# An attention kernel whose last column pairs get an order of work of their own

## What was changed

From the middle of pair 14 on, the loop's body is left and the rest is written out for each engine.

- Scores: the `run_sm` of column 31 follow those of column 30 at once, ahead of the `run_st` of column 30. For columns 30 and 31 the maxima are kept in bank 7 in place of bank 5. Three of the last eight units of `run_st` (`IN_SM`) use the banks of `run_sm`, before it was two of the last four.
- Sums of columns 29 and 30 are taken by TensorE from the probabilities directly, with twice the matmuls, in place of `add_keys` on GpSimd.
- The last pair's residual is loaded into `xt`, x's own tile, once GpSimd has read that for the last time, and the output is built and stored there.
- The output jobs of columns 26 to 31, those of three pairs, run in the part that is written out; the last two columns have tiles of their own for the gated output and its high and low parts, in memory of `xn` and `stage`. The six matmuls whose result isn't used (L1482) are gone.
- The shift rows of column 31 are sent by SyncE in place of ScalarE's queue.
- In the loop, the load of the last group of stacked queries is issued ahead of the store of an output. The pads between tiles change.

The diff is cut; the new semaphores, the early `return` of each loop body at the last pair, and pads are among what is left out.

```diff
@@ -116,11 +116,8 @@
         bv_row = sb("bv_row", [P, HD])
         consts_col = sb("consts_col", [P, 6])
         keep = sb("keep", [P, NQ, I])
-        w_hi = {n: sb(f"w_hi_{n}", [P, NC, HD], F32R) for n in "vo"}
-        w_lo = {n: sb(f"w_lo_{n}", [P, NC, HD], F32R) for n in "vo"}
-        sb("pad_w", [P, 32])
-        w_hi.update({n: sb(f"w_hi_{n}", [P, NC, HD], F32R) for n in "qkg"})
-        w_lo.update({n: sb(f"w_lo_{n}", [P, NC, HD], F32R) for n in "qkg"})
...
@@ -177,7 +173,15 @@
         xt = sb("xt", [P, NQ, 2, C])
+        xn_at = nc.sbuf_base
         xn = sb("xn", [P, NQ * 2, C])
+        og_last = nc.alloc_sbuf_tensor_at("og_last", [P, NM, S], F32, offset=xn_at)
+        ogt_last = [nc.alloc_sbuf_tensor_at(f"og_last{i}", [P, NM, S], F32R, offset=stage_at + i * STAGE_BYTES)
+                    for i in range(2)]
+        ogt_even = [nc.alloc_sbuf_tensor_at(f"og_even{i}", [P, NM, S], F32R,
+                                            offset=stage_at + 2 * STAGE_BYTES + i * NM * S * 4) for i in range(2)]
...
@@ -200,13 +204,20 @@
         sm_psum = psum[:, 2:4, :]
         o_psum = psum[:, 4, :]
         sum_psum = psum[:, 5, 0:P]
-        neg_max = psum[:, 5, P:P + NQ * NH].rearrange("p (q h) -> p q h", q=NQ)
+        def neg_max(c):
+            return psum[:, 7 if c >= LAST - 1 else 5, P:P + NQ * NH].rearrange("p (q h) -> p q h", q=NQ)
         last_sums = (psum[:, 5, 0:S], psum[:, 0, 0:S])
         last_o = (psum[:, 4, 0:S], psum[:, 3, 0:S])
         last_out = (psum[:, 1, 0:C], psum[:, 2, 0:C])
         job_psum = [psum[:, bank, :] for bank in (6, 7, 0, 1, 2, 3)]
+        IN_SM = ((LAST - 1, 3), (LAST, 1), (LAST, 3))
...
@@ -453,13 +473,17 @@
                     stack("q", pair + 1, 1 - par, 2)
                 if left >= 1:
                     stack("k", pair + 1, 1 - par, 3)
+                if left >= 1 and not first:
+                    stack("q", pair + 1, 1 - par, 3)
                 if pair >= 2:
                     store_out(pair - 2, par)
-                if left >= 1 and not first:
-                    stack("q", pair + 1, 1 - par, 3)
                 load_rsum(even, 0)
                 if left >= 4:
                     load_x(pair + 4)
+                if left == 1:
+                    sp.wait_ge(s_affine, 2 * PAIRS - 3)
+                    sp.dma_start(xt[:, :, :, :], x_cols[:, :, 2 * PAIRS - 2:2 * PAIRS, :]).then_inc(s_xres_last, 16)
                 load_residual(pair, half, par)
                 if left >= 2:
...
@@ -467,12 +491,19 @@
                     stack("q", pair + 2, par, 1)
             over_pairs(sp, body)
+            load_rsum(LAST - 2, 1)
+            sp.wait_ge(s_shift, LAST + 1)
+            for r in range(2):
+                sp.dma_start(qs[1][SHIFT_ROW + r:SHIFT_ROW + r + 1, :, S:2 * S].bitcast(F32),
+                             shift[NH * r:NH * (r + 1), :].bitcast(F32)).then_inc(s_shift_row, 16)
+            load_rsum(LAST - 1, 0)
+            store_out(PAIRS - 3, 1)
             store_out(PAIRS - 2, 0)
             sp.wait_ge(s_drained["out"], 2 * PAIRS - 1)
-            sp.dma_start(out_cols[:, :, 2 * PAIRS - 2, :], xb[:, 1, :, 0, :]).then_inc(s_stored[1], 16)
+            sp.dma_start(out_cols[:, :, 2 * PAIRS - 2, :], xt[:, :, 0, :]).then_inc(s_stored[1], 16)
             for q in range(NQ):
                 sp.wait_ge(s_last_drained, q + 1)
-                sp.dma_start(out_cols[:, q, 2 * PAIRS - 1, :], xb[:, 1, q, 1, :]).then_inc(s_stored[1], 16)
+                sp.dma_start(out_cols[:, q, 2 * PAIRS - 1, :], xt[:, q, 1, :]).then_inc(s_stored[1], 16)
             sp.wait_ge(s_stored[0], 16 * (PAIRS // 2))
...
@@ -595,7 +626,10 @@
                 if c > 0:
                     pool.wait_ge(s_og_lo, c)
-                pool.wait_ge(s_rsum_loaded, 16 * (c + 1))
+                if c == LAST - 1:
+                    pool.wait_ge(s_rsum_last, 16)
+                else:
+                    pool.wait_ge(s_rsum_loaded, 16 * (c + 1))
                 pool.wait_ge(s_og_raw, c + 1)
                 nc.gpsimd.tensor_tensor(og[:, :, :], og_raw[:, :, :], rsum_all[:, b], ALU.mult).then_inc(s_og, 1)
...
@@ -640,18 +676,34 @@
                 if left >= 3:
                     scale_x(pair + 3)
                     shift_x(pair + 3)
-                if left >= 1:
-                    add_keys(odd, 0)
-                    add_keys(odd, 1)
+                if left == 1:
+                    return
+                add_keys(odd, 0)
+                add_keys(odd, 1)
                 add_bo(pair, half, par)
                 normalise(even, 0)
+            def last_lo(m):
+                pool.wait_ge(s_last_hi, 1 + m)
+                nc.gpsimd.tensor_tensor(ogt_last[1][:, m, :], og_last[:, m, :], ogt_last[0][:, m, :].bitcast(F32), ALU.subtract)\
+                         .then_inc(s_last_lo, 1)
             over_pairs(pool, body)
-            og_lo(LAST - 1, 0)
-            for m in range(NM):
-                pool.wait_ge(s_og_hi, LAST + 1 + m)
-                nc.gpsimd.tensor_tensor(ogt[1][1][:, m, :], og_raw[:, m, :], ogt[1][0][:, m, :].bitcast(F32), ALU.subtract)\
-                         .then_inc(s_og_lo, 1)
+            normalise(LAST - 3, 0)
+            og_lo(LAST - 3, 0)
+            add_bo(PAIRS - 2, (PAIRS - 2) // 2, 0)
+            pool.wait_ge(s_xres_last, 16)
+            rows = xt[:, :, :, :].rearrange("p q i c -> p (q i) c")
+            nc.gpsimd.tensor_tensor(rows, rows, bo_row[:, :].unsqueeze(1).to_broadcast([P, NQ * 2, C]), ALU.add).then_inc(s_xb, 1)
+            normalise(LAST - 2, 1)
+            og_lo(LAST - 2, 1)
+            normalise(LAST - 1, 0)
+            last_lo(0)
+            pool.wait_ge(s_og_hi, LAST)
+            nc.gpsimd.tensor_tensor(ogt_even[1][:, :, :], og[:, :, :], ogt_even[0][:, :, :].bitcast(F32), ALU.subtract)\
+                     .then_inc(s_og_lo, 1)
+            last_lo(1)
         @block.scalar
...
@@ -687,9 +739,10 @@
                 if unit == 0 and c > 0:
                     act.wait_ge(s_o, c)
                     act.wait_ge(s_sums, c)
-                    act.wait_ge(s_key_sums, 2 * c)
-                scores = sm_psum if c == LAST and unit % 2 else st_psum
+                    if c < LAST - 1:
+                        act.wait_ge(s_key_sums, 2 * c)
+                scores = sm_psum if (c, unit) in IN_SM else st_psum
                 nc.scalar.activation(probs[:, unit // 2, unit % 2, :, :].rearrange("p g q -> p (g q)"),
                                      scores.rearrange("p b n -> p (b n)"), ACT.Exp).then_inc(s_exp, 1)
...
+            og_hi(LAST - 3, 0)
+            exps(LAST - 1, 0)
+            store_rsum(LAST - 2, 1)
+            exps(LAST - 1, 1)
+            exps(LAST - 1, 2)
+            exps(LAST - 1, 3)
+            exps(LAST, 0)
+            store_rsum(LAST - 1, 0)
+            exps(LAST, 1)
+            act.wait_ge(s_filled["out"], 2 * PAIRS - 4)
+            og_hi(LAST - 2, 1)
+            exps(LAST, 2)
+            exps(LAST, 3)
+            last_hi(0)
+            act.wait_ge(s_og, LAST)
+            nc.scalar.activation(ogt_even[0][:, :, :], og[:, :, :], ACT.Copy).then_inc(s_og_hi, 1)
+            last_hi(1)
...
@@ -940,16 +1013,16 @@
                 for h in range(2):
                     dve.wait_ge(s_sm[h], 4 * c + unit + 1)
-                    nc.vector.tensor_reduce(neg_max[:, :, unit + 4 * h], sm_psum[:, h, :].rearrange("p (q k) -> p q k", q=NQ),
+                    nc.vector.tensor_reduce(neg_max(c)[:, :, unit + 4 * h], sm_psum[:, h, :].rearrange("p (q k) -> p q k", q=NQ),
                                             X, ALU.max, negate=True).then_inc(s_max[h], 1)
             def split_shift(c):
                 for h in range(2):
                     dve.wait_ge(s_max[h], 4 * c + 4)
-                nc.vector.tensor_copy(max_parts[:, :, 0:NH], neg_max).then_inc(s_max_hi, 1)
+                nc.vector.tensor_copy(max_parts[:, :, 0:NH], neg_max(c)).then_inc(s_max_hi, 1)
                 dve.wait_ge(s_max_hi, c + 1)
-                nc.vector.tensor_tensor(max_parts[:, :, NH:2 * NH], neg_max, max_parts[:, :, 0:NH].bitcast(F32), ALU.subtract)\
+                nc.vector.tensor_tensor(max_parts[:, :, NH:2 * NH], neg_max(c), max_parts[:, :, 0:NH].bitcast(F32), ALU.subtract)\
                          .then_inc(s_max_lo, 1)
                 if c > 0:
...
@@ -995,7 +1068,7 @@
                     dve.wait_ge(s_filled["out"], 2 * pair + number + 1)
                     dve.wait_ge(s_xb, pair + 1)
                     for q in range(NQ):
-                        dst = xb[:, par, q, number, :]
+                        dst = xt[:, q, number, :] if pair == PAIRS - 1 else xb[:, par, q, number, :]
                         mask_col = keep[:, q, 2 * pair + number:2 * pair + number + 1]
                         last = nc.vector.scalar_tensor_tensor(dst, psb[:, q * C:(q + 1) * C], mask_col, dst,
...
@@ -1106,6 +1181,25 @@
                     row_aggregate(pair + 3)
             over_pairs(dve, body)
```

(173 more changed lines are left out.)

3 lines of the change are left out of this document (removed).

## What the kernel has to compute

```python
x = x + msa(_gn(x))                       # _gn: group norm, 32 groups, statistics over all of x
def msa(m):                               # m: (1, s=256, i=256, c=256), h = 8 heads of d = 32
    m_norm = layernorm(m) * ln_w + ln_b
    q, k, v = (to_heads(m_norm @ w.T) for w in (wq, wk, wv))    # (b, i, h, s, d), times the mask
    gate = sigmoid(to_heads(m_norm @ wg.T + bg))
    logits = einsum('bihqd,bihkd->bihqk', q, k) / sqrt(d)       # masked pairs: -1e9
    attn = softmax(logits, axis=-1)                             # over 256 keys
    o = einsum('bihqk,bihkd->bihqd', attn, v) * gate * mask
    return o @ wo.T + bo
```

## The kernel as it stood

| what | value |
|---|---|
| median of 3 runs | 734.01 us |
| profiled execution, its own time | 737.19 us |
| its span on the slowest core (core 6) | 735.6 us |
| spans of the eight cores | 724.5 to 735.6 us |
| PE busy over the span | 587.3 us (80%) |
| PE busy in 660 to 680 us | 19.84 of 20.00 us |
| PE busy in 690 to 700 us, granted clock | 7.75 of 10.00 us, 1.00 |
| PE busy in 700 to 710 us, granted clock | 8.92 of 10.00 us, 0.66 |
| PE busy in 720 to 736 us, granted clock | 6.37 of 16.00 us, 0.67 |

### Profiler output for the unedited kernel

One profiled execution on the slowest core, in us unless ns is written; L12 is line 12 of the kernel. 1 busy time (PEld: TensorE's weight loads), 2 busy tenths in 40 slices (PEclk: granted clock), 3 DMA queues, 4 the chain that ended last, 5 costly groups with the idle time before them and its releaser, 6 DMA issues.

```text
span 735.6 us, 16471 instructions; the slowest of 8 cores (724.5 to 735.6 us)
## 1 busy us (share of the span) xinstructions
PE 587.3 (80%) x5085; PEld 505.6 (69%) x5085; DVE 554.7 (75%) x1130; ACT 244.1 (33%) x323; POOL 442.4 (60%) x444
## 2 busy tenths in 40 slices
PE   0184556445448888899999999999999999999894
PEld 0184546444448677788878879888888788798674
DVE  4877677777765665797887878878888888788663
ACT  0000121000002333455444545454454455455341
POOL 2131222121114656888889888988888899876653
PEclk9999999999999998999999999999999999999987
DMA  8999999999933683767768668678686687686622
GB/s 274 338 342 332 329 335 336 342 331 339 346 124 83 152 185 109 182 165 206 163 182 212 156 194 203 169 211 198 163 227 159 171 207 176 174 205 148 172 74 79
DMA packets 66922, 156.23 MB, mean 212 GB/s; under 512 B 10515, under 2 KB 19322, under 8 KB 58634
## 3 DMA queue, kind: packets, MB, share of 16 engines
q1 hardware_dynamic: 60134, 151.26, 71.4%
q10 hardware_dynamic: 6416, 3.33, 1.7%
q0 software_dynamic: 288, 0.59, 0.3%
HBM read 93.82 MB, written 10.47 MB: 142 GB/s over the span
## 4 chain that ended last, share of the span: by engine, by line
PE 30%; SPq 25%; DMA 23%; issue 6%; DVE 5%; POOL 5%; ACT 4%; ACTq 0%; DVEq 0%; POOLq 0%
DMA xs<-x_groups 16%; SPq L329 12%; SPq L354 9%; PE psum L1266 9%; PE psum L1328 5%; POOL key_sums L612 4%; PE psum L1305 4%; PE psum L1287 3%; DMA qs<-stage_q 3%; ACT probs L693 3%; PE psum L1277 3%; PE psum L1362 2%; DVE gn_stats L858 2%; PE psum L1344 2%; DMA xb<-x_own 1%
## 5 line engine op out<-in xcount | busy, mean ns | idle before, releaser
L858 DVE BATCH_NORM_STATS2 gn_stats<-xs 128x6 f32<-128x512 f32 x256 | 158.1, 681 | 56.6 <-DMA xs<-x_groups 56.3
L943 DVE TENSOR_REDUCE psum<-psum 128x2 f32<-128x512 f32 x256 | 164.8, 689 | 44.7 <-PE psum L1305 42.6
L612 POOL TENSOR_TENSOR key_sums<-probs 128x1024 f32<-128x1024 f32 x62 | 148.0, 2389 | 37.4 <-ACT probs L693 37.1
L693 ACT ACTIVATE probs<-psum 128x1024 f32<-128x1024 f32 x128 | 131.1, 1025 | 93.8 <-PE psum L1328 93.6
L1180 PE MATMUL psum<-tile_dev,mean_weight 128*128 128x8 f32 x128 | 36.4, 358 | 79.2 <-POOL tile_square L530 79.2
L1328 PE MATMUL psum<-qs,ks 99*128 99x256 f32 x512 | 84.2, 287 | 9.2 <-ACT probs L693 6.1
L1180 PEld LDWEIGHTS psum<-tile_dev,mean_weight 128*128 128x128 f32 x128 | 32.8, 317 | 83.7 <-issue 83.7
L1305 PE MATMUL psum<-ks,qs 97*128 97x256 f32 x512 | 85.7, 287 | 4.3 <-DMA ks<-stage_k 2.5
L528 POOL TENSOR_SCALAR tile_dev<-gn_stats,gn_pilot 128x8 f32<-128x8 f32 x64 | 19.8, 309 | 110.6 <-DVE gn_stats L858 97.4
L1305 PEld LDWEIGHTS psum<-ks,qs 97*128 97x128 f32 x512 | 74.7, 191 | 13.3 <-issue 8.0
L1328 PEld LDWEIGHTS psum<-qs,ks 99*128 99x128 f32 x512 | 70.9, 193 | 12.9 <-issue 12.4
(11 more groups left out here) (182 smaller groups left out, 1353.9 us busy)
## 6 DMA issues: line engine op xcount, KB each, us to landing
xs<-x_groups SPq DMA_DIRECT2D x64, 1024.0 KB, 29.1
qs<-stage_q SPq DMA_DIRECT2D x180, 128.0 KB, 2.7
ks<-stage_k SPq DMA_DIRECT2D x180, 128.0 KB, 2.6
xt<-x_own SPq DMA_DIRECT2D x16, 512.0 KB, 4.5
xb<-x_own SPq DMA_DIRECT2D x16, 512.0 KB, 5.4
rsum_all<-rsum_rows SPq DMA_DIRECT2D x31, 256.0 KB, 3.0
out<-xb SPq DMA_DIRECT2D x15, 512.0 KB, 4.6
rsum_rows<-rsum ACTq DMA_DIRECT2D x31, 64.0 KB, 2.4
```

Of the source, the lines that this page charges most:

```text
L612: nc.gpsimd.tensor_tensor(key_sums[:, m, :, :], probs[:, m, 0, :, :], probs[:, m, 1, :, :], ALU.add)\
L693: nc.scalar.activation(probs[:, unit // 2, unit % 2, :, :].rearrange("p g q -> p (g q)"), scores.rearrange("p b n -> p (b n)"), ACT.Exp).t ...
L858: last = nc.vector.bn_stats(gn_stats[:, j, n, :], xs[:, j % STAT_BUFFERS, n * STAT_CHUNK:(n + 1) * STAT_CHUNK])
L943: nc.vector.tensor_reduce(neg_max[:, :, unit + 4 * h], sm_psum[:, h, :].rearrange("p (q k) -> p q k", q=NQ), X, ALU.max, negate=True).then ...
```

## On the chip

Change in run time: -1.2%.

The kernel takes 723.6 us (median of 4 runs, 722.85 to 724.39) against 733.21 us before (median of 4, 731.19 to 734.11). The ratio is 0.9875 with a 95% interval of 0.9852 to 0.9898, so about 9.2 us (1.25% of 733.21) are gone. The spans of the eight cores in the profiled execution are 715.7 to 722.2 us; before they were 724.5 to 735.6 us.

The account below looks back on a forecast made before the run. It took waits in the last 50 us to set the pace, TensorE having almost no gaps in the loop. Gains of 6 + 5 less 3 took 8 to 9 us off 734.01 us: 725.3 us, range 721.0 to 730.0 us.

Parts of the forecast that it names:

- the wait for the last residual: Tail: GpSimd stands 7.53 us for the late-loaded residual, TensorE 6.74 us; loading it early into x's tile gains 6 us.
- the forecast of what comes next: Tail, residual wait gone: column 30's sums through DRAM stay, ending about when TensorE's last weighted sums do.
- In the loop TensorE has almost no gaps, so the change can act only in the last 50 us: Loop and tail: no gain expected in the loop; waits set the pace only in the last 50 us.
- the scores of column 31 run ahead: Tail: column 31's scores and maxima fill ScalarE's 5.10 us wait in column 30's exchange of maxima; 4 to 6 us gained.
- some 3 us of costs: Tail: some 2 us for direct sums and three more VectorE output drains, 1 us or so for TensorE's clock.
- gaps that bring TensorE's clock down: Near the end: a cost of 1 us or so, set against the gains.
- The way to the other side: Loop: SyncE's new queue order or moved tiles cost 12 us over 15 pairs, ending at 738 us; chance of slower 0.03.

## Review

### Why the sum was right and two of its terms were not

The time forecast was 725.3 us, and 723.6 us was measured; of the reasons behind it one held, one was too large, and one was missing.

**The main cause: the wait for the last residual.** Held. The forecast said that GpSimd stands 7.53 us for the last pair's residual because its load is issued late, that this holds back the normalisation of column 30 and with it TensorE for 6.74 us, and that an early load into x's tile wins 6 us, until the sums' own way through DRAM ends the wait. With the early residual alone the kernel took 0.993 of the time before (0.990 to 0.996), 5.2 us less; the stretch after the loop's last gate job fell from 54.8 to 48.6 us, mean of eight cores. This is over half of the 9.2 us. The trace of that kernel shows the sums' store and load (3.14 and 3.18 us) at the place of the residual on the chain that ended last, so the forecast of what comes next held as well.

One half of the reason given for the late load was too strong: that it stood behind the load of the sums in SyncE's queue. In core 6 before, the residual's buffer in `xb` came free only when the store of pair 13, issued at 709.57 us, had landed at 712.38 us. The place in the queue cost the 2.1 us from there to 714.50 us (2.1 to 4.4 us in the eight cores); the rest of the delay was the buffer. It is x's own tile that allows the load at 684.48 us in the whole change (core 0). A kernel with only the two loads swapped was not run; by these rows its residual would have landed some 2 us earlier, and so it would have gained some 2 us in place of 5 (an estimate). The Trainium skill, on the page "DMA: Bandwidth & Descriptors", section "Anatomy of one DMA — SWDGE (gpsimd) path", says that DMA engines don't wait on semaphores and any such wait happens on the issuing sequencer before dispatch. The trace agrees in this kernel's hardware queue: the residual was issued at 714.50 us, right after the load of the sums at 713.89 us, and that one had waited for the sums' store, which landed at 713.77 us.

**The step that missed: "In the loop TensorE has almost no gaps, so the change can act only in the last 50 us."** It was read from 20 us of one core (19.84 us busy). One edit lies in the loop, the load of the last group of stacked queries ahead of the store of an output; I named it only as a way to lose time. In the kernel before, this load was issued behind the store's 512 KB. The store itself waited for nothing in the loop, but with the store ahead of it the load was issued 0.95 us after the last load of k in place of 0.18 us, and landed 1.2 us later. Some 0.8 us of the 1.2 us are the later issue; whether the rest is the store's data was not tested. ScalarE had to wait for that load before it could write the next staged q, 10.5 us in sum per core. With the order alone changed the wait fell to 1.0 us, the loop from 445.3 to 441.7 us (444.1 us with the old order on the same chip as the latter), and the kernel took 0.9967 of the time before (0.9943 to 0.999), 2.4 us less; with the order alone put back in the whole change the wait returned to 10.1 us and the loop to 445.7 us. There the order also acts in the tail: TensorE stood 1.8 us per core for that load in the part written out, and not at all with the new order. In 415 us of the loop TensorE stood 10.7 us before and 8.9 us after, which a window of 20 us with 0.16 us of gaps didn't show.

**The term that was too large: the scores of column 31 run ahead.** Forecast were 4 to 6 us, less some 3 us of costs, so 2 to 3 us net, together with two sets of banks and direct sums. All of the change that is neither residual nor queue order measured 0.9 us on one chip (732.23 against 733.1 us, both with the old queue order) and 0.5 ± 0.6 us on cores 0 to 3 of another (720.1 against 720.6 us, both with the new one), while the tail in the traces is shorter by 2.4 us there (46.6 against 49.0 us). So it is worth between nothing and some 2 us, and the lower end of the forecast isn't quite ruled out. The forecast read the 5.10 us in which ScalarE stood as time to be won. But the exchange of column 30's maxima stays, and what fills the gap also delays what follows: from the shift to the first exponentials it is now 5.98 us in place of 4.05 us. TensorE takes its instructions in order, has three units of column 31's first scores ahead of column 30's second in place of one, and starts the latter without a wait. Part of this comes back at the end, where column 31's exponentials have their maxima early: in the two profiled slowest cores the last exponentials end 29.8 us after the start of the part written out (710.00 - 680.16) in place of 32.2 us (717.63 - 685.40). Some of it goes again behind the last weighted sums, where the output jobs of columns 28 and 29 now run: from there to the end it is 10.1 us, against 9.0 us with the early residual alone (means of eight cores). And one of the costs had the wrong sign: 1 us was set against the gain for gaps that bring TensorE's clock down, but in the tail TensorE was at half of full speed for 15.5 us before, 8.1 us with the early residual alone and 3.7 us with the whole change, again means of eight cores. How the banks, the direct sums and the scores share in the rest was not taken apart.

So 6 + 2.5 + 0 was forecast for residual, scores and loop, and 5.2, between nothing and 2, and 2.4 to 3.1 us were measured. The missing term made up for the one that was too large; the good total owes something to that.

**The way to the other side**, that the queue's new order or the moved tiles cost 0.8 us in each of 15 pairs, did not come: the order wins time, and with the order put back and the tiles moved the loop takes 445.7 us against 445.3 us before.

### What to carry to other kernels

Ask for every transfer not only when its data is needed but what holds it back: a buffer that comes free late, a wait ahead of it in the queue, or only another transfer ahead of it. Here one load of a residual, held back by its buffer and by the sums' wait, and one of stacked queries behind a store of 512 KB made up over 7 of some 8 to 9 us. When a gap of an engine is filled with later work, count what the filling pushes back on the in-order engine that does it, and credit only the part of the gap that the chain to the end sees. And a diff's smallest edit, if it stands in the loop, is multiplied by the loop: here two lines moved were worth 2.4 us, and all of the rescheduled scores between nothing and some 2 us.

### What the runs showed that I had not expected

- A small transfer behind two large ones: with the first scores of column 31 late, the two shift rows (8 KB each) were issued from 694.63 us, just after the loads of two residuals (512 KB each, 693.16 and 694.11 us), and the chain shows 5.78 us for them. With the early residual alone the same transfer showed 2.44 us; there the two loads were issued earlier ahead of it (688.91 and 690.59 us, the shift rows from 692.93 us). The chain that ended last in core 7 of the first:

```profile
694.63 0.63 ACTq L754
695.29 5.78 DMA qs<-shift
```

  One core of the kernel with the early residual and the new queue order repeats it. In its core 7 the loads were issued at 705.37 and 706.31 us and the shift rows from 708.02 us, and TensorE stood 2.63 us for them; in its other cores it stood 0.45 us at most:

```profile
713.97 0.72 PE L1337 MATMUL psum<-qs,ks 99*128 99x256 f32 x4 [2.63 <-DMA qs<-shift]
```

  That the large loads are the cause was not tested. In the whole change TensorE stands for this transfer in none of the eight cores, since column 31's scores cover it.
- With the gaps gone the granted clock stands higher: 0.83 in 700 to 720 us and 0.67 in 720 to 736 us of core 6 before, 0.90 and 1.00 in the last two stages of core 0 after. Before, it was at half from 701.5 to 708.3 us, behind a stretch with short gaps (7.75 of 10.00 us busy in 690 to 700 us), and fell again at 722.0 us, while TensorE stood its 6.74 us; the output job behind the gap ran at about 0.41 us for each of its twelve matmuls; after, those that follow the weighted sums at once took 0.28 us each, all but the first. The Trainium skill, page "TensorE: Matmul & The Clock Gate", section "Part 1: The HAM clock gate (the "warmup" mystery)", has the throttled state as the default, which activity releases. The rows agree in direction.
